# Self-attention: first transposes and fourth scores between queries and keys; cross-attention: one unit's second scores ahead of the maxima's spread

**Profiler page.** How to read it: one execution, slowest core, us unless ns; L and a number is a source line. 1 busy time by engine, 2 the same in 40 slices (tenths; PEclk the granted TensorE clock), 3 DMA queues, 4 the chain that set the end, 5 groups by cost and what they waited for, 6 DMA issues and landing times. The chain is left out here.

```text
span 1574.0 us, 25624 instructions
## 1 busy us (share of the span) xinstructions
PE 1541.9 (98%) x8912; PEld 1267.5 (81%) x8912; DVE 1198.5 (76%) x1777; ACT 1030.6 (65%) x1746; POOL 912.1 (58%) x590
## 2 busy tenths in 40 slices
PE   7899999999999999999999999999999999889999
PEld 6688888888888888888888888888888876568888
DVE  4778787887778787878788878787878798875555
ACT  4767766777677666776677667666776766653332
POOL 3756665766666666666665656666666655741220
PEclk9999999999999999999999999999999999999999
DMA  6202020111111111111111111111111100201110
GB/s 214 79 14 76 12 78 11 54 37 44 46 45 37 54 37 53 37 42 48 43 47 43 47 43 47 43 48 43 48 42 48 35 13 18 62 18 45 40 40 27
DMA packets 61925, 73.03 MB, mean 46 GB/s; under 512 B 4080, under 2 KB 60656, under 8 KB 61808
## 3 DMA queue, kind: packets, MB, share of 16 engines
q1 hardware_dynamic: 61808, 71.53, 14.8%
HBM read 70.47 MB, written 1.05 MB: 45 GB/s over the span
## 5 line engine op out<-in xcount | busy, mean ns | idle before, releaser
L315 POOL TENSOR_TENSOR pT_lo<-pex,pT_hi 128x512 fp32r<-128x512 f32 (+1 forms) x416 | 566.2, 1362 | 460.3 <-ACT pT_hi L414 456.9
L408 ACT ACTIVATE sT<-ps_s 128x512 f32<-128x512 f32 x416 | 247.9, 596 | 369.4 <-DVE smax L568 312.1
L568 DVE TENSOR_TENSOR smax<-ps_s,smax 128x512 f32<-128x512 f32 (+1 forms) x352 | 241.4, 686 | 164.6 <-PE ps_s L681 159.9
L525 DVE TENSOR_TENSOR acc<-acc,pex 128x512 f32<-128x512 f32 (+1 forms) x352 | 343.3, 975 | 0.2
L702 PE MATMUL ps_o<-pT_hi,ctx_hi 128*128 128x512 f32 x832 | 332.2, 399 | 3.0 <-POOL pT_lo L315 2.9
L681 PE MATMUL ps_s<-qk_hi,ctxT_hi 128*128 128x512 f32 x832 | 333.0, 400 | 2.0 <-ACT sT L408 1.4
L681 PE MATMUL ps_s<-qk_lo,ctxT_hi 128*128 128x512 f32 x832 | 324.6, 390 | 0.0
L681 PE MATMUL ps_s<-qk_hi,ctxT_lo 128*128 128x512 f32 x832 | 324.1, 390 | 0.0
L702 PE MATMUL ps_o<-pT_lo,ctx_hi 128*128 128x512 f32 x768 | 299.4, 390 | 0.0
L702 PE MATMUL ps_o<-pT_hi,ctx_lo 128*128 128x512 f32 x768 | 299.3, 390 | 0.0
L557 DVE TENSOR_TENSOR pex<-sT,ps_m 128x512 f32<-128x512 f32 x416 | 280.9, 676 | 19.7 <-PE ps_m L722 14.6
(11 more groups left out here) (181 smaller groups left out, 1887.0 us busy)
## 6 DMA issues: line engine op xcount, KB each, us to landing
ctxT_raw<-in_ctxT_dram SPq DMA_DIRECT2D x64, 416.0 KB, 3.6
ctx_raw<-in_ctx_dram SPq DMA_DIRECT2D x64, 384.0 KB, 3.7
w_raw<-in_experts_dram SPq DMA_DIRECT2D x10, 768.0 KB, 4.8
ctx_raw<-in_tail_dram SPq DMA_DIRECT2D x16, 128.0 KB, 4.4
wq<-in_Wq_dram SPq DMA_DIRECT2D x2, 512.0 KB, 6.2
wkT<-in_WkT_dram SPq DMA_DIRECT2D x2, 512.0 KB, 7.0
ctx_raw<-in_tail_dram SPq DMA_DIRECT2D x16, 64.0 KB, 4.4
wv<-in_Wv_dram SPq DMA_DIRECT2D x1, 1024.0 KB, 7.0
```

The costliest lines, as they stand in the source:

```text
L315: pool.tensor_tensor(pT_lo[0:w, m0 % NH_, :], pex[0:w, m0 % NP_, :], pT_hi[0:w, m0 % NH_, :].bitcast(F32), ALU.subtract).then_inc(lo_done, 1)
L408: act.activation(sT[:, c, :], ps_s[:, BANK[c], :], ACT.Copy).then_inc(s_ready, 1)
L525: dve.tensor_tensor(acc[0:wk, :], q, p, ALU.add).then_inc(acc_done, 1)
L568: dve.tensor_tensor(smax[0:w, :], ps_s[0:w, BANK[c], :], before, ALU.max).then_inc(max_done, 1)
```

**Starting point.**

- median of 3 runs: 1576.78 us (1575.8 to 1577.73)
- the profiled execution: 1575.79 us, span 1574.0 us
- granted TensorE clock, mean: 0.998
- TensorE busy: 1541.9 us (98%)
- VectorE busy: 1198.5 us (76%)
- ScalarE busy: 1030.6 us (65%)
- GpSimd busy: 912.1 us (58%)

**Task.**

```python
def reference(x, ctx, ...):
    x = x + xattn(layernorm(x), ctx)     # 16 heads of 64: softmax(q k^T / 8) v, then Wo
    x = x + attn(layernorm(x))           # 16 heads of 16 over the 64 tokens of a batch:
                                         # softmax(q k^T / 4 + alibi) v, then out_w
    x = x + ffn(layernorm(x))            # softmax router, top 2 of 8 experts, silu(x w1) * (x w3) w2,
                                         # plus the shared experts sw1, sw3, sw2
    return x
```

**Patch.** On TensorE, the first transposes of probabilities and the fourth tile's scores go between the projections of queries (0 and 1) and of keys (2 and 3). ScalarE takes the first transposes and the third exponential ahead of its key copies; VectorE does the fourth tile's scores and the third sums ahead of its own. The first product with v waits for ScalarE's key copies only, the second for VectorE's. On GpSimd the first expert's low part moves from the head to behind the last tile's division. In cross-attention the second unit's second scores go ahead of the spread of the maxima.

```diff
             def slot(i, u0, c):
...
-                if scored(u0):
-                    scores()
+                if scored(u0) and (u0 != 1 or c != 1):
+                    scores(c)
...
+                if u0 == 1 and c == 0:
+
+                    scores(1)
                 if weighed(u0) and c == 0:
                     pe.wait_ge(cmax_ready, i * 4 + u0)
...
             shift(0)
             shift(1)
-            expert_weights(0, 0)
             normalise(0)
             shift(2)
             for i in range(NT):
...
                 if i < NT // 2:
                     add_bout(NT // 2 + i)
+                if i == NT - 2:
+                    expert_weights(0, 0)
             for m in range(4):
                 split_xnT(m)
...
             take_q(1)
+            take_prT(0)
+            exp(2)
             take_k(0)
             act.wait_ge(wv_in, 16)
             for i in range(NT):
-                take_prT(i)
+                if i >= 1:
+                    take_prT(i)
...
-                if i + 2 < NT:
+                if 1 <= i < NT - 2:
                     exp(i + 2)
...
             sums(1)
+            scores(3)
+            sums(2)
             take_k(1)
-            for i in range(NT + 1):
-                if 1 <= i < NT - 1:
+            for i in range(1, NT + 1):
+                if 2 <= i < NT - 1:
                     sums(i + 1)
-                if i >= 1:
-                    residual(i - 1)
+                residual(i - 1)
...
                 elif i == 0:
                     pe.wait_ge(kd_act_ready, 4)
+                else:
                     pe.wait_ge(kd_dve_ready, 4)
...
             scores(2)
-            for n in range(4):
-                if n >= 2:
-                    pe.wait_ge(qT_ready, n - 1)
+            make_qk(0)
+            make_qk(1)
+            transpose_probs(0)
+            scores(3)
+            for n in range(2, 4):
+                pe.wait_ge(qT_ready, n - 1)
                 make_qk(n)
...
-                if i < NT:
+                if 1 <= i < NT:
                     transpose_probs(i)
-                if i + 3 < NT:
+                if 1 <= i < NT - 3:
                     scores(i + 3)
```

More of the change, by code:

```diff
@@ L670, in slot, with scores @@
                 n, n0 = i * (4 * NC) + (NC * u0 + c), NC * u0 + c
-                def scores():
+                def scores(c):
+                    n = NC * u0 + c
                     if c == 0 and u0 % 4 < 2:
```

**After the run.** The kernel needs nearly the same time, 0.3% more.

The changed kernel took 1581.33 us (median of 7 runs, 1580.04 to 1583.22) against 1576.68 us for the kernel before in the same series: ratio 1.003, 95% interval 1.002 to 1.004. That is 4.65 us slower by the medians. The profiled execution, the fastest of the seven, took 1580.04 us, its span 1578.3 us against 1574.0.

What follows compares the result with a forecast made beforehand. VectorE was taken to pace the self-attention from the fourth scores on, with everything at its end waiting for the first normalised x2 tiles. Sum: 1576.8 + 3.4 + 0.6 + 0 = 1580.8 us, range 1577.0 to 1583.5.

Steps and rivals of the forecast that it cites:

- VectorE waits for the end of GpSimd's instruction: End of self-attention: inverse roots and four x2 normalisations wait out GpSimd's moved subtraction when both work from SBUF, 3.4 us.
- The whole delay reaches the experts: Behind the x2 normalisations: the 3.4 us delay passes whole to the transposes and the experts' first matmul.
- a lower clock at 1 to 2 us: TensorE behind the longer wait for x2: a lower clock could add 1 to 2 us, outside the sum.
- The head gains nothing: Self-attention's head: first multiplication with v waits for ScalarE's key copies, starts where it did; 0, give or take 0.5 us.
- Cross-attention, 0.6 us forecast: Second unit: second scores fill TensorE's 0.78 us wait for the maxima, but the first weighing moves 0.6 us back.
- The way to not slower: VectorE's normalisations run undisturbed, the subtraction hides in GpSimd's idle time: about 1577.3 us; chance within 0.2% 0.33.

**Why the prediction was right.**

The forecast of 1580.8 us, slower, held against 1581.33 us, and so did its cause. The main cause of the loss is the moved subtraction on GpSimd: alone in the kernel before it cost 3.5 us (1580.56 against 1577.07 us), and started only after the four normalisations of x2, with all the rest of the change in place, it cost nothing that can be measured (1577.33 us). That the sum came so close is in part luck, as the second point shows.

- **VectorE waits for the end of GpSimd's instruction: right.** It was read from one operation on 4 columns that took 1.15 instead of 0.16 us and ended 0.02 us after GpSimd's division. In the changed kernel the next such operation took 3.34 us and ended 0.02 us after the subtraction, an excess of 3.18 us where 3.4 us were forecast. The page "SBUF — State Buffer" of the Trainium skill, section "Who interferes with whom", gives the rule: VectorE and GpSimd share one pair of ports, an exclusive lock, and a VectorE instruction with two inputs in SBUF contends for it with a GpSimd instruction that reads SBUF, while one with at most one SBUF input, outside the two-port modes, does not. The traces agree on both sides: the tensor_tensor with two SBUF inputs waited 3.18 us, and with the subtraction behind the normalisations two copies out of PSUM ran inside it in their usual 1.27 us; in the changed kernel a residual, one input from PSUM, ran inside GpSimd's subtraction of a maximum in 0.36 us (1369.30 inside 1368.05 to 1369.95).
- **The whole delay reaches the experts: right, and more than whole.** The delay was to be passed on whole to the transposes of x2 and the experts. The normalisations came 3.79 us later, of which 0.60 us had come from before the inverse roots. TensorE waits for them, because the transposes of x2 stand ahead of tile 7's work in its list. Behind this 2.97 us wait its granted clock was 0.50, the transposes of x2 took 2.21 instead of 1.59 us and those of tile 7 behind them 1.91 instead of 1.04, and the first expert matmul came 5.14 us later: 1.35 us more. With the move alone the way from the normalisations to that matmul was longer by the same 1.35 us (8.24 against 6.89). The forecast named a lower clock at 1 to 2 us, but left it out of its sum. About 0.8 us (5.14 - 4.3) were given back behind, by what no run shows, so the net was 4.3 us in the profiled execution. The sum had neither term, and that they partly cancel is the luck in its 4.0 us of loss, where 4.65 us were measured.
- **The head gains nothing: right, in detail.** Its first product with v was to wait for ScalarE's later key copies instead of VectorE's and to start as before. ScalarE's key copies began 2.10 us later against the stage's start (1357.91 - 1355.46 - 0.35; 1.9 us were forecast for the projection ahead of them), and the first product with v moved by 0.20 us (0.55 - 0.35), within the 0.5 us allowed. With the subtraction put back in the head, 1578.21 us were measured, against 1577.07 us before, so the new order brought no gain there either.
- **Cross-attention, 0.6 us forecast: direction right in the traces, size a little high.** The second scores ahead of the maxima's spread were to move the first weighing back. It came 0.42 us later, and the self-attention started 0.35 us later. With these scores moved ahead alone, 1577.78 against 1577.07 us were measured, inside the interval, so the total time does not show this cost. The forecast missed that TensorE's clock would fall behind the longer wait here too; that was absorbed: between 60 and 80 us TensorE was busy 19.51 us in the changed kernel and 18.19 us before.
- **The way to not slower (VectorE undisturbed, 1577.3 us)** did not come about; but it is the time measured, 1577.33 us, once the subtraction was kept off the normalisations.

**What to carry to other kernels.**

An idle gap of one engine is free only if the engine that works beside it does not need the same path: before work is moved into a GpSimd gap, look at which VectorE instructions run there, and whether any of them gets longer beside a GpSimd instruction. A tiny VectorE operation that lasts far longer than others of its size, and ends with a GpSimd instruction, is the sign to look for in the timeline. Two inputs in SBUF are not the only case. In the kernel before, a VectorE operation with one tensor input waited for a GpSimd division too, 1.40 us where the same operation took 0.17 us with GpSimd idle:

```profile
1383.62 1.40 DVE L1109 TENSOR_SCALAR lnt<-mv 128x4 f32<-128x4 f32 x1
...
1397.01 0.17 DVE L1109 TENSOR_SCALAR lnt<-mv 128x4 f32<-128x4 f32 x1
```

```profile
1383.09 1.90 POOL L937 TENSOR_TENSOR pr<-pr,pinv 128x1024 f32<-128x1024 f32 x1
```

The four normalisations are operations of this kind, with one tensor and two columns as scalars. At the start of the self-attention three of them took 4.17 us beside 3.69 us of GpSimd's fills with zeros, and four took 1.38 us beside an idle GpSimd. So they might have waited for the subtraction themselves, had the small operation ahead of them not done so; no run here tries that. If the gap is still wanted, start the long GpSimd instruction behind the short critical chain: one semaphore wait brought back all the loss that can be measured here.

**What the runs showed of the hardware.**

VectorE got in between two GpSimd instructions that followed each other directly: the first blocked tensor_tensor ended 0.02 us after the division, and the next one then waited for the whole subtraction. So a chain of small operations with two SBUF inputs can pay once for each GpSimd instruction in a row, 1.15 and then 3.34 us here; a reciprocal on 4 columns (0.16 us at 1387.69, beside the division) paid nothing.

A TensorE wait of 2.37 to 2.39 us ahead of the first weighing was followed by a lower granted clock in the changed kernel, in the one with the second scores alone (0.66 at 49 to 54 us in both, a part of it at the 1.2 GHz level) and in the one with the subtraction put back (0.67), where the kernel before with its 1.41 us wait kept 1.00; but the kernel in which GpSimd waited for the normalisations had the same 2.38 us wait, and kept 1.00 in that stretch. So the drop does not follow from the wait alone in every execution, and what decides it stays open.

The same shows in the self-attention's head, where all six kernels have one wait of 2.2 us ahead of the second half of v. In three profiled executions (the subtraction put back, the move alone, the subtraction behind the normalisations) the granted clock at 1345 to 1350 us was 0.66 to 0.73 and the 64 matmuls behind the wait took 5.08 to 5.43 us; in the other three it was 1.00 and they took 3.77 us. That is 1.3 to 1.7 us between single executions where no edit touches this wait, so kernels are compared by the medians of many runs, and points of two timelines only with this difference in mind.
